# Decay layer of a graph network: two chunks side by side, one mask instruction, norms on VectorE

## The diff under test

The fourth pass (second layer) takes its chunks in the order `COMM`. The decay layer works on two neighbouring chunks at once (`DECAY`), six or seven block rows: one mask instruction for both, and counts, weights and products for each side in turn. Its steps are written out, without loops and branches. Masks for the first steps are made between parts of the second layer's last norm. VectorE, not ScalarE, takes the accumulators out and adds them, so that `out5` has one matmul per block, and VectorE alone does the norms that GpSimd took part in. Rings of masks, weights and counts have three places each.

```diff
+COMM = [(10, 3), (3, 4), (7, 3), (0, 3)]
+DECAY = [((7, 3), (10, 3)), ((0, 3), (3, 4))]
+MASK_RING = WEIGHT_RING = COUNT_RING = 3
+TOTAL5 = 4 * NB
-EARLY_NORMS = [(HB, NB, (1, 21), (2, 7)), (0, CHUNKS[2][0], (3, 3), (3, 8))]
+NORMS5 = [(HB, HB), (7, 6), (0, 7)]
...
         # GpSimd
-            for nth, (b0, b1, _, _) in enumerate(EARLY_NORMS):
...
         # TensorE
+            def counts(g, side):
+                n, i = divmod(g, NB)
+                s0, cnt = DECAY[n % 2][side]
+                at = (s0 - DECAY[n % 2][0][0]) * P
+                o = banks[:, 4 + (2 * g + side) % COUNT_RING, 0:cnt * P]
+                if side == 0:
+                    pe.wait_ge(m_rdy, g + 1)
+                if 2 * g + side >= COUNT_RING:
+                    pe.wait_ge(w_rdy, 2 * g + side - COUNT_RING + 1)
+                last = pe.matmul(o, tri_sb[:, 0, :], suffix[g % MASK_RING][:, at:at + cnt * P], start=True, stop=(i == 0))
+                if i:
+                    last = pe.matmul(o, tri_sb[:, 1, :], suffix[(g - 1) % MASK_RING][:, at:at + cnt * P], start=False, stop=True)
+                last.then_inc(c_done, 1)
+            arrives = {0: 1, 3: 3, 6: 2, 10: 4}
+            def neighbours(g, side):
...
+                pe.wait_ge(w_rdy, 2 * g + side + 1)
+                if n == 0 and i in arrives:
+                    pe.wait_ge(spl_rdy, NC + max(v for at, v in arrives.items() if at <= i))
+                if i == 0:
+                    if n:
+                        pe.wait_ge(c5[side], n)
+                    else:
+                        pe.wait_ge(y4, 2 * NC + 2)
+                pe.matmul(banks[:, 2 * side, 0:w], split_of(NB - 1 - i)[:, 0, 0:2 * D], wt[side][g % WEIGHT_RING][:, 0:w],
+                          start=(i == 0), stop=(i == NB - 1))
...
+            for g in range(TOTAL5):
+                n, i = divmod(g, NB)
+                for side in range(2):
+                    counts(g, side)
+                    for before in {0: [g - 1] if n else [], 1: [], 2: [g - 2, g - 1]}.get(i, [g - 1]):
+                        neighbours(before, side)
+                if g and g % 2 == 0:
+                    for side in range(2):
+                        low_parts(g - 2, side)
+                if n and i == 5:
+                    out5(n - 1)
...
         # VectorE
+            def masks(g):
+                n, i = divmod(g, NB)
+                s0, cnt = DECAY[n % 2][0][0], sum(c for _, c in DECAY[n % 2])
+                if i == 0:
+                    dve.wait_ge(arrived, (4 * HB + 10, 5 * HB, 5 * HB + 6, 6 * HB)[n])
+                if g >= MASK_RING:
+                    dve.wait_ge(c_done, 2 * (g - 1))
+                dst, a = split(suffix[g % MASK_RING], cnt), a_slot[:, s0:s0 + cnt, NB - 1 - i, :]
+                if i:
+                    dve.wait_ge(m_rdy, g)
+                    dve.scalar_tensor_tensor(dst, a, 0.0, split(suffix[(g - 1) % MASK_RING], cnt), ALU.not_equal, ALU.add)\
+                        .then_inc(m_rdy, 1)
+                else:
+                    dve.tensor_scalar(dst, a, 0.0, None, ALU.not_equal).then_inc(m_rdy, 1)
...
+                if m == 2 * NC - 1:
+                    dve.wait_ge(prod, 8 * NC)
+                    for g in range(MASK_RING):
+                        masks(g)
...
+                for _ in norm_parts(by_block(x2), by_block(x2), (2 * NC + m) * LN_STEPS, cnt, 2 * NC + m):
+                    for g in itertools.islice(early, 1):
+                        masks(g)
...
+            def sums5(n, side):
+                w = DECAY[n % 2][side][1] * P
+                dve.wait_ge(w_used[side], PAIRS * (n + 1))
+                if n:
+                    dve.wait_ge(o5, n)
+                chain(dve.tensor_copy(oh[side][:, 0:w], banks[:, 2 * side, 0:w]))
+                dve.tensor_tensor(oh[side][:, 0:w], banks[:, 2 * side + 1, 0:w], oh[side][:, 0:w], ALU.add).then_inc(c5[side], 1)
...
+            for g in range(MASK_RING + 5, TOTAL5):
+                n, i = divmod(g, NB)
+                masks(g)
+                if n and i in (2, 3):
+                    sums5(n - 1, i - 2)
+                if n and i in (8, 9):
+                    read5(n - 1, i - 8)
+                if n >= 2:
+                    if i == 10:
+                        early = norm5(n - 2, 4 if n == 2 else 6)
+                    if i in (10, 12, 14, 17, 19):
+                        next(early, None)
```

More of the change, by code:

```diff
@@ L23 @@
+import itertools
 import struct
@@ L48 @@
 PAIRS = NB // 2
+COMM = [(10, 3), (3, 4), (7, 3), (0, 3)]
+DECAY = [((7, 3), (10, 3)), ((0, 3), (3, 4))]
+COMM_SLOTS = [s for s0, cnt in COMM for s in range(s0, s0 + cnt)]
+DECAY_SLOTS = [s for two in DECAY for s0, cnt in two for s in range(s0, s0 + cnt)]
+MASK_RING = WEIGHT_RING = COUNT_RING = 3
+TOTAL5 = 4 * NB
 assert sum(c for _, c in CHUNKS) == HB and NB % 2 == 0
+assert sorted(COMM_SLOTS) == sorted(DECAY_SLOTS) == list(range(HB))
 CUT = 100
@@ L185, in gnn_kernel @@
         fold1, fold2, l0w3, bt63 = words(at, 2 * D), words(at + 2 * D, 2 * D), words(at + 4 * D, D), words(at + 5 * D, D)
-        yt_w = [max(cnt for _, cnt in CHUNKS[n::2]) * P for n in range(2)]
+        yt_w = [max(cnt for _, cnt in CHUNKS[n::2] + COMM[n::2]) * P for n in range(2)]
         yt = [words(REGION, yt_w[0]), words(REGION + yt_w[0], yt_w[1])]
-        tmp4 = words(0, 4 * D)
         xt2 = words(512, 2 * P).rearrange("p (q i) -> p q i", i=P)
@@ L195, in gnn_kernel @@
         SPL_W = 3 * D // 2
-        seven, ten = CHUNKS[2][0], CHUNKS[3][0]
-        spl_at = {0: 3 * REGION, HB: 2 * REGION - seven * SPL_W, HB + seven: 3 * REGION + HB * SPL_W, HB + ten: 0}
-        assert REGION + sum(yt_w) + seven * SPL_W <= 2 * REGION and (HB + ten - seven) * SPL_W <= REGION
+        spl_at = {0: 3 * REGION, HB: 2 * REGION + 3 * 448, HB + 3: 2 * REGION - 4 * SPL_W, HB + 7: 0, HB + 10: 3 * REGION + HB * SPL_W}
+        assert 16 * SPL_W <= REGION and 3 * 448 + 3 * SPL_W <= REGION
         def split_of(j, cnt=1):
@@ L203, in split_of @@
             return words(spl_at[first] + (j - first) * SPL_W, cnt * SPL_W).bitcast(BF16).rearrange("p (j c) -> p j c", c=3 * D)
[L206 to L212, removed]
+        suffix = [words(2 * REGION + 448 * n, 448).bitcast(BF16) for n in range(MASK_RING)]
+        wt = [[words(320 + 192 * n, 192).bitcast(BF16) for n in range(WEIGHT_RING)],
+              [words(320 + 576 + 256 * n, 256).bitcast(BF16) for n in range(WEIGHT_RING)]]
+        assert 3 * SPL_W <= 320 and 320 + 576 + 768 <= REGION
+        oh = [words(REGION, 384), words(REGION + 384, 512)]
+        assert 384 + 512 + 4 * SPL_W <= REGION
         nf = words(0, NB * D).rearrange("p (b c) -> p b c", c=D)
@@ L287, in gnn_kernel @@
         spl_rdy = sem("split_ready")
-        ci = sem("suffix_masks_built")
+        m_rdy = sem("suffix_masks_ready")
         c_done = sem("counts_done")
         w_rdy = sem("weights_ready")
-        w_used = sem("weights_used")
-        c5, o5, y5 = (sem(f"decay_{n}") for n in ("sum_in_sbuf", "out", "out_read"))
+        w_used, c5 = ([sem(f"{name}_{side}") for side in "ab"] for name in ("weights_used", "decay_sum_in_sbuf"))
+        o5 = sem("decay_out")
+        y5 = sem("decay_out_read")
         pm_t = sem("deviation_ready")
@@ L345, in _ @@
                     sp.dma_start(a_flat[:, s], a_blocks[s]).then_inc(ld[s], 16)
-            with sp.Fori(2, 5) as g:
+            with sp.Fori(2, 4) as g:
                 for c, (s0, cnt) in enumerate(CHUNKS):
@@ L350, in _ @@
                         sp.dma_start(a_flat[:, s], a_blocks[((g + 1) % 2) * HB + s]).then_inc(ld[s], 16)
-            for c, (s0, cnt) in enumerate(CHUNKS):
+            for c, (s0, cnt) in enumerate(COMM):
                 for s in range(s0, s0 + cnt):
-                    sp.wait_ge(ci, 2 * NB * (c + 1))
-                    sp.dma_start(a_flat[:, s], a_blocks[s]).then_inc(ld[s], 16)
-            sp.wait_ge(y5, 2 * NC + 2)
+                    sp.wait_ge(prod, 6 * NC + c + 1)
+                    sp.dma_start(a_flat[:, s], a_blocks[HB + s]).then_inc(ld[s], 16)
+            for n, two in enumerate(DECAY):
+                for s0, cnt in two:
+                    for s in range(s0, s0 + cnt):
+                        sp.wait_ge(m_rdy, NB * (n + 1))
+                        sp.dma_start(a_flat[:, s], a_blocks[s]).then_inc(ld[s], 16)
+            sp.wait_ge(y5, 8)
             sp.dma_start(late_sb, late).then_inc(l_ld, 16)
@@ L423, in _ @@
         def _(pool):
-            with pool.Fori(0, 6) as g:
+            with pool.Fori(0, 4) as g:
                 for s in range(HB):
@@ L428, in _ @@
                     pool.sem_inc(arrived, 1)
[L430 to L455, removed]
-            for nth, (b0, b1, _, _) in enumerate(EARLY_NORMS):
[L458 to L470, removed]
+            for g, order in ((4, COMM_SLOTS), (5, DECAY_SLOTS)):
+                for s in order:
+                    pool.wait_ge(ld[s], 16 * g + 16)
+                    pool.sem_inc(arrived, 1)
```

(227 more changed lines are left out.)

31 lines of the change are left out of this document (7 added, 24 removed).

## What the kernel has to compute

```python
def L2(input, adj, weight, bias):
    support = input @ weight
    mask = (adj != 0).astype(support.dtype)
    rank = jnp.cumsum(mask, axis=1)
    deg = rank[:, -1:]
    k = jnp.minimum(deg, 100.0)
    pos = rank - (deg - k)
    w = mask * jnp.where(pos > 0, 0.5 ** (k - pos), 0.0)
    return w @ support + bias

x = layernorm(x + L0(x, adj, ...))    # Chebyshev: three products with adj
x = layernorm(x + L1(x, t, adj, ...)) # "comm": one product with adj, tanh MLP
x = layernorm(x + L2(x, adj, ...))    # decay
x = layernorm(x + L3(x, adj, ...))    # hyperbolic log map, per pair of rows
```

## The kernel as it stood

| | before |
|---|---|
| time, median of 3 runs | 833.23 us (832.87 to 836.08) |
| profiled execution | 834.08 us, span 832.3 us |
| TensorE matmul busy | 735.5 us (88%) |
| VectorE busy | 439.7 us (53%) |
| ScalarE busy | 296.2 us (36%) |
| GpSimd busy | 182.6 us (22%) |
| masks, L1158, x416 | 141.4 us |
| weights, L854, x208 | 116.0 us |
| granted TensorE clock | 0.944 of full speed |

### Profiler output for the unedited kernel

One profiled execution on the slowest core, in us unless ns is written; L12 is line 12 of the kernel. 1 busy time (PEld: TensorE's weight loads), 2 busy tenths in 40 slices (PEclk: granted clock), 3 DMA queues, 4 the chain that ended last, 5 costly groups with the idle time before them and its releaser, 6 DMA issues.

```text
span 832.3 us, 12215 instructions
## 1 busy us (share of the span) xinstructions
PE 735.5 (88%) x3916; PEld 315.9 (38%) x3916; DVE 439.7 (53%) x1213; ACT 296.2 (36%) x446; POOL 182.6 (22%) x192
## 2 busy tenths in 40 slices
PE   5598699999999999998699998989279999999870
PEld 5234244444444445444244443344142332332230
DVE  0000000000233354545787879878668888888966
ACT  0100000000101023323477766746055555555352
POOL 0000000000000000000000006162028888786650
PEclk9989899999999999999699999979589999999895
DMA  9999953992499148910066860000000764474001
GB/s 320 426 426 426 427 229 139 395 428 106 184 397 424 64 192 370 425 81 1 1 247 249 327 248 0 0 1 0 5 1 1 328 266 196 202 322 165 0 1 44
DMA packets 17909, 167.77 MB, mean 202 GB/s; under 512 B 4794, under 2 KB 5243, under 8 KB 5499
## 3 DMA queue, kind: packets, MB, share of 16 engines
q1 hardware_dynamic: 17852, 167.06, 49.1%
HBM read 166.20 MB, written 0.85 MB: 201 GB/s over the span
## 4 chain that ended last, share of the span: by engine, by line
PE 78%; DVE 9%; DMA 6%; issue 4%; ACT 2%; POOL 1%; DVEq 0%; SPq 0%; POOLq 0%; ACTq 0%
PE banks L519 33%; PE banks L683 9%; PE banks L625 6%; DMA slots<-a_blocks 5%; PE banks L725 5%; PE banks L627 4%; PE banks L640 4%; PE banks L726 4%; PE banks L644 3%; PE banks L529 2%; PE banks L502 1%; DVE work L1158 1%; DVE slots L1350 1%; DMA slots<-xt 1%; POOL slots L490 1%
## 5 line engine op out<-in xcount | busy, mean ns | idle before, releaser
L519 PE MATMUL banks<-slots,work 128*64 128x384 f32 (+1 forms) x1664 | 308.8, 525 | 18.5 <-issue 9.7
L519 PEld LDWEIGHTS banks<-slots,work 128*64 128x64 f32 x1664 | 117.1, 139 | 182.7 <-issue 168.6
L490 POOL TENSOR_TENSOR slots<-slots 128x512 f32<-128x512 f32 (+1 forms) x126 | 147.9, 1203 | 85.2 <-DVE slots L1350 85.1
L1158 DVE SCALAR_TENSOR_TENSOR work<-slots,work 128x256 bf16<-128x256 f32 (+1 forms) x416 | 141.4, 402 | 30.1 <-PE banks L627 26.1
L854 ACT ACTIVATE work<-banks,cols 128x384 uint16<-128x384 f32 (+1 forms) x208 | 116.0, 608 | 65.1 <-PE banks L627 64.6
L928 ACT ACTIVATE slots<-banks,cols 128x1024 f32<-128x1024 f32 (+1 forms) x91 | 95.5, 1053 | 88.4 <-PE banks L726 75.7
L440 POOL TENSOR_TENSOR work<-work 128x224 f32<-128x224 f32 (+3 forms) x8 | 6.7, 833 | 499.4 <-DMA slots<-a_blocks 498.7
L683 PE MATMUL banks<-slots,work 128*64 128x512 f32 (+1 forms) x364 | 93.2, 592 | 1.4 <-POOL slots L490 1.4
L816 ACT COPY work<-banks 128x384 f32<-128x384 f32 (+1 forms) x32 | 16.2, 506 | 219.5 <-PE banks L519 219.5
L625 PE MATMUL banks<-work,tri_sb 128*128 128x384 bf16 (+1 forms) x208 | 74.4, 358 | 17.2 <-DVE work L1158 17.1
L1350 DVE SCALAR_TENSOR_TENSOR slots<-slots,banks 128x1024 f32<-128x1024 f32 (+1 forms) x63 | 71.2, 1139 | 6.3 <-ACT slots L928 5.5
(11 more groups left out here) (171 smaller groups left out, 576.4 us busy)
## 6 DMA issues: line engine op xcount, KB each, us to landing
slots<-a_blocks SPq DMA_DIRECT2D x78, 1664.0 KB, 17.7
slots<-a_blocks SPq DMA_DIRECT2D x4, 6656.0 KB, 18.8
slots<-a_blocks SPq DMA_DIRECT2D x1, 3328.0 KB, 12.2
slots<-xt SPq DMA_DIRECT2D x1, 845.0 KB
work<-x_nat SPq DMA_DIRECT2D x1, 832.0 KB, 9.2
out<-work SPq DMA_DIRECT2D x1, 768.0 KB
cst<-consts SPq DMA_DIRECT2D x1, 451.0 KB, 15.6
work<-early SPq DMA_DIRECT2D x1, 192.0 KB, 7.5
```

The source lines that it names most:

```text
L490: pool.tensor_tensor(s, s, a6(t % 2, 2 * h + u, cnt), ALU.mult).then_inc(mul_p, 1)
L519: last = pe.matmul(banks[side * D:(side + 1) * D, c % 2, 0:cnt * P], operand[:, order[at], :], a_slot[:, s0:s0 + cnt, order[at], :], start ...
L1158: dve.scalar_tensor_tensor(split(ci_buf[g % RING], cnt)[:, b:e], a_slot[:, s0 + b:s0 + e, NB - 1 - i, :], 0.0, split(later, cnt)[:, b:e], ...
```

## Measured

The edit saved 3.3% of the run time.

| | before | after |
|---|---|---|
| median of 3 runs | 833.23 us (832.87 to 836.08) | 805.18 us (804.96 to 808.30) |
| span of the profiled execution | 832.3 us | 803.1 us |
| TensorE matmul busy | 735.5 us | 710.6 us |
| VectorE busy | 439.7 us | 418.3 us |
| GpSimd busy | 182.6 us | 148.0 us |

The ratio is 0.9665, with a 95% interval of 0.9617 to 0.9714: 28 us less.

A forecast was written before the change was run, and what follows sets the result against it. The prediction took TensorE as the pacer of the decay layer, about 154 us of its 185 us. Early masks 8, weight matmul 5 and waiting 20, minus costs 11, gave 22 us less: 811 us, range 801 to 823.

The forecast's parts named there:

- most of the 20 us of waiting: Decay layer: some 20 us of TensorE waiting mostly goes, with GpSimd idle, no loop turn, no branches and fewer mask instructions.
- The single mask instruction: Decay layer: two mask instructions per chunk and step become one; VectorE's masks fall to about 99 us from over 140.
- The early masks: Start of decay layer: masks made ahead of and between parts of the last norm remove waiting, 8 us less.
- The wait that the forecast read as 10.2 us: TensorE's wait between the second layer's last product and the decay layer's first count, said to go; 8 us counted.
- One weight matmul per block instead of two: Decay layer: one of the two f32 matmuls per block that apply the layer's weight goes, 5 us less.
- a pair of steps ... 1.36 us, ... 26 blocks by 26 steps need about 154 us: Decay layer: TensorE's pace on a three-block chunk, 0.227 us per block and step, so about 154 us of its 185 us.
- The costs: Decay layer: accumulators on VectorE, three chunk changes, norm pieces between masks, shared first masks, sums at the end; 11 us added.
- the fourth pass keeps its length: Second layer, ahead of the decay layer: its fourth pass takes as long as before, no change in time.
- the forecast's strongest rival: Decay layer: VectorE's single queue stalls TensorE at every norm, clock drops, kernel takes 838 us; chance of slower 0.04.
- 33 us of gains: Decay layer: the forecast's gains of 8, 5 and 20 us, which its rival said would be eaten.

## Looking back

### Why the prediction was right, and where its terms were off

The forecast was 811 us (801 to 823), 22 us less than before; the kernel takes 805.18 us, 28 us less. Point by point:

- **The main cause is GpSimd's absence beside VectorE's masks, worth 11.5 to 14.7 us of the 28.** The forecast had "most of the 20 us of waiting" go, and named GpSimd, loop turn, branches and fewer instructions together, without saying how much each is worth. The kernel before without GpSimd's norm arithmetic, all else and all waits kept, took 818.58 us against 833.30; the changed kernel with GpSimd work added beside its masks, for which nothing waited, took 816.72 us against 805.18. Beside GpSimd a mask of 768 elements took 1.41 us instead of 0.96, and masks and GpSimd products both started one every 1.50 us; in the kernel before two masks of 256 elements took 2.04 us instead of 0.42 each. TensorE then waited and its clock fell to 0.83 (545 to 565 us); without GpSimd it stayed at 1.00 there. The Trainium skill, SBUF — State Buffer, section "SBUF: two separate sides", says that a VectorE instruction with two SBUF inputs and a GpSimd instruction that reads SBUF lock one port pair against each other: the first to start has it "for the whole instruction; the other fully blocks". The masks have two SBUF inputs and GpSimd's products read SBUF, and the equal periods agree with taking turns, but not with the whole of both instructions: a mask alone takes 0.96 us and a GpSimd product that started clear of a mask 0.82 us (at 514.07 us), 1.78 us together, while the period was 1.50.
- **The single mask instruction was over-rated.** The forecast named the fall of mask time from over 140 us to about 99 among the gains (the masks with a running sum measured 102 us). With two mask instructions for a step the changed kernel took 806.80 us, 1.6 us more, which its spread does not tell from nothing: VectorE had idle time, most of it ended by TensorE's counts.
- **The early masks were sized about right.** Forecast 8 us; without them the kernel took 811.72 us, 6.5 us more: TensorE waited and went on at the lower clock (0.75 over 10 us). The wait that the forecast read as 10.2 us runs from the start of the second layer's last matmul in the chain; TensorE was idle for 8.6 us in one piece before its first count.
- **One weight matmul per block instead of two: 5 us forecast, about 5.5 us by the trace.** Six blocks take 1.28 us at the full clock, as three had before; 26 blocks at 0.21 us. No run isolated it.
- **The step that failed is "a pair of steps ... 1.36 us, ... 26 blocks by 26 steps need about 154 us", taken as a floor for both kernels.** TensorE's pace rose: two steps of six blocks took 2.73 us before and 2.50 us after, with the same matmuls. Both sides' 64-column products (`low_parts`) now follow one another, so there are 52 turns between 128- and 64-column products instead of 104, at about 0.22 us each, 11 to 12 us by the trace. With each side's issued apart the two steps took 2.73 us again and the kernel 810.89 us, 5.7 us more. The diff held the new order, and the gaps were in the trace of before; the forecast put them at nothing. The Trainium skill, TensorEngine Tiling (Array Packing), section "Key Properties" of "Tiling Modes", says that "Changing tiling mode (not just tile) drains the TensorE"; the gaps of about 0.1 us on either side of these products agree with it.
- **The costs were put too low: 11 us forecast, about 14 us by the trace.** At the first chunk change the 64-column products start 5.17 us apart (431.71 and 436.88 us), where two steps of seven blocks need 2.88 us: 2.3 us lost, and 2.1 and 2.2 us at the other two. At the end 2.55 us lie between the last product and the weight matmuls, 0.9 us before. Beside the first norm on VectorE six times two steps took 18.6 us instead of 15.0, 3.6 us lost, and beside the second about 0.9 us were lost. And "the fourth pass keeps its length" missed 1.3 us: its first chunk is now the one whose norm is the last to be ready. So the forecast's strongest rival, VectorE stalling TensorE at the norms, was there at a small size, but the granted clock stayed at 1.00 (485 to 555 us). Its 838 us does not follow from its own terms: 33 us of gains eaten give 833 us, and 844 us with the 11 us of costs on top.

That the forecast came within 6 us is in part luck: it left out the pace, put the costs 3 us too low, and counted 20 us of waiting where 14.7 us for GpSimd and 2.5 us for the loop turn are seen. The costs are counted against the new pace, so the pace goes into the sum with its 11.5 us by the trace, not with the 5.7 us that undoing it cost: 14.7 + 6.5 + 11.5 + 5.5 + 1.6 - 14.0 = 25.8 us, against 28. One piece of the rest is seen: a gap of 2.5 us at the loop turn on VectorE, which is gone with the loop. That was not isolated by a run, and terms measured one at a time need not add up.

### What to carry to other kernels

Work put on GpSimd is not free because GpSimd is idle: beside VectorE instructions with two SBUF inputs both engines took turns here, and 34 us of GpSimd norms cost the kernel 14.7 us; look at the mean of a VectorE group with and without GpSimd beside it. Group matmuls of like column width, as every turn between widths left a gap on TensorE even with nothing to wait for. A pace read from the old trace is a floor only for the old order of instructions.

### What the runs showed that was not expected

- GpSimd's products of 128x384 and VectorE's masks of 128x768 fell into step, one of each every 1.50 us, less than the 0.96 and 0.82 us that they take alone add up to.
- A turn from 128-column to 64-column products and back cost about 0.22 us, whether two or four of the latter stood between.
- Of 11 to 12 us that the slower pace should have cost, 5.7 us reached the end: beside the first norm, where VectorE sets the time, the same steps took 18.8 us at the slower pace and 18.6 us at the faster one.
